# A GRU and a ternary feed-forward block on eight cores: the update gate's sums move to banks of their own, and the token gains move to TensorE

### What is the reference?

```python
def cell(h, x):
    gi = x @ W_ih + b_ih
    gh = h @ W_hh + b_hh
    i_r, i_z, i_n = jnp.split(gi, 3, axis=-1)
    h_r, h_z, h_n = jnp.split(gh, 3, axis=-1)
    r = jax.nn.sigmoid(i_r + h_r)              # reset
    z = jax.nn.sigmoid(i_z + h_z)              # update
    n = jnp.tanh(i_n + r * h_n)                # candidate
    h_new = (1.0 - z) * n + z * h
    return (h_new, h_new)

def _linear_bit(x, w, g):                      # w1, w2 have 2048 outputs, w3 512
    xq = _act_quant(_rmsnorm(x, g))            # round(x * 127 / max|x|), per token
    wq = _ternary_quant(w)                     # round(tanh(w / mean|w|)) * arctanh(mean|w|)
    return jnp.einsum('bsd,od->bso', xq, wq)

hidden = silu(_linear_bit(c, w1, g1)) * _linear_bit(c, w2, g2)    # c: the GRU's states
out = x + _linear_bit(hidden, w3, g3)
```

### Which lines change?

1. The update gate's sums get three banks of their own (update_bank); reset and the recurrent part of the candidate stay in sum_bank. The products, the kept gate sums and their return by put_gates go in two parts, 256 and 128 columns. The bank of the input sums and the bank of the turned rows become one.
2. ScalarE opens reset and update with one sigmoid each. It then makes keep_new = (1 - update) * H_SCALE itself, which VectorE made before without the scale, and stores the update gate's sums; VectorE stores only 256 columns. GpSimd's share_old waits for the update sigmoid.
3. VectorE writes the candidate's product into PSUM and adds from there; share_new is a plain product of two tiles.
4. x_t is loaded in four parts, each before its part of w_ih.
5. The gains g1 and g2: TensorE multiplies the transposed tokens by diagonal matrices, which ScalarE builds in two coarse steps. The copy of the tokens (take_tokens) and the products on VectorE and GpSimd (token_gains) go. Maxima, squares and scaling read PSUM.
6. The root's work on GpSimd goes over two steps for each iteration. In the last pass two fills (matmuls whose result is not used) ahead of put_gates replace three behind it.

```diff
-        sum_bank, x_bank, h_bank, shift_bank = bank[0:3], bank[3:5], bank[5:7], bank[7]
+        sum_bank, update_bank, x_bank, shift_bank = bank[0:3], bank[3:6], bank[6], bank[7]
+        h_bank = x_bank
...
-            sp.dma_start(xT[:, :, :], x_t.rearrange("(k p) n -> p k n", p=P)).then_inc(x_in, 16)
             for k in range(KC):
+                sp.dma_start(xT[:, k, :], x_t[k * P:(k + 1) * P, :]).then_inc(x_in[k], 16)
...
             def share_of_old(t, before):
-                pool.wait_ge(opened_done, t + 1)
+                pool.wait_ge(update_done, t + 1)
...
-                if t == LOG:
-                    first_root()
-                if LOG < t <= LOG + NEWTON:
-                    next_root(t - LOG)
-                if t == GAINS:
-                    token_gains(ffn, 0)
+                if LOG <= t < LOG + 2:
+                    first_root(t > LOG)
+                if LOG + 2 <= t < LOG + 2 * (NEWTON + 1):
+                    next_root((t - LOG) // 2, (t - LOG) % 2)
...
-                for m in range(KC):
-                    pe.matmul(sum_bank[t % RING][tile(m), 0:G3], by_c[:, tile(m)], gates[:, s, 0:G3], start=True,
-                              stop=False, skip_group_check=True)
+                for to, cols, done in ((sum_bank, slice(0, 2 * P), gates_kept), (update_bank, slice(2 * P, G3), update_kept)):
+                    at_least(pe, done, kept)
+                    for m in range(KC):
+                        pe.matmul(to[slot(t)][tile(m), 0:cols.stop - cols.start], by_c[:, tile(m)], gates[:, s, cols],
+                                  start=True, stop=False, skip_group_check=True)
...
                 last.then_inc(S.tok_ps, 1)
+                for i, done in ((0, S.xg_a), (1, S.xg_b)):
+                    for c in range(KC):
+                        last = pe.matmul(bank[GAIN_BANK[j][i]][:, c * P:(c + 1) * P], hist[:, j, c, :], diag[:, i, c, :],
+                                         start=True, stop=True, skip_group_check=True)
+                    last.then_inc(done, 1)
...
-                    products(t, change_hi[:, t % RING, :], whh_hi).then_inc(sums_ps, 1)
+                    products(t, change_hi[:, t % RING, :], whh_hi, False).then_inc(sums_ps, 1)
+                    products(t, change_hi[:, t % RING, :], whh_hi, True).then_inc(update_ps, 1)
...
+                if LAST + 1 < t < MAIN - 1:
+                    fill(sum_bank[slot(t + 1)], 2)
                 if t + 1 < MAIN:
                     put_gates(t + 1, main_count)
...
-                        fill(sum_bank[(t - 1) % RING], 3)
...
-                act.activation(opened[:, :], sums[:, P:G3], ACT.Sigmoid, scale=scale).then_inc(opened_done, 1)
+                act.activation(reset, of_reset, ACT.Sigmoid, scale=scale).then_inc(reset_done, 1)
+                if mode != "blind":
+                    act.wait_ge(update_ps, c.inputs(t))
+                act.activation(update, of_update, ACT.Sigmoid, scale=scale).then_inc(update_done, 1)
+                act.wait_ge(update_done, t + 1)
+                act.activation(keep_new[:, :], update, ACT.Identity, scale=NEG_H, bias=H_SCALE).then_inc(keep_done, 1)
                 act.wait_ge(inner_done, t + 1)
                 act.activation(inner[:, :], inner[:, :], ACT.Tanh).then_inc(cand_done, 1)
+            def keep_update(t, s):
+                act.activation(gates[:, s, quarter(2)], update_bank[slot(t)][:, 0:P], ACT.Identity, scale=INV_C)\
+                    .then_inc(update_kept, 1)
...
-                act.activation(htok[j], bank[TOK_BANK[j]][:, :], ACT.Identity, scale=INV_H).then_inc(S.tok_sb, 1)
...
-                act.activation(scr[:, j, :], htok[j], ACT.Square, accum_out=st[:, j, 0:1]).then_inc(S.ss_done, 1)
+                act.activation(scr[:, j, :], bank[TOK_BANK[j]][:, :], ACT.Square, scale=INV_H, accum_out=st[:, j, 0:1]).then_inc(S.ss_done, 1)
...
-                    dve.scalar_tensor_tensor(out=inner[:, :], in0=sum_bank[t % RING][:, quarter(0)], scalar=INV_C,
+                    dve.scalar_tensor_tensor(out=part, in0=sum_bank[slot(t)][:, quarter(0)], scalar=INV_C,
                                              in1=reset, op0=ALU.mult, op1=ALU.mult).then_inc(inner_a, 1)
                 dve.wait_ge(inner_a, t + 1)
-                dve.tensor_tensor(inner[:, :], inner[:, :], gates[:, s, quarter(3)], ALU.add).then_inc(inner_done, 1)
+                dve.tensor_tensor(inner[:, :], part, gates[:, s, quarter(3)], ALU.add).then_inc(inner_done, 1)
...
-                dve.tensor_scalar(keep_new[:, :], update, -1.0, 1.0, ALU.mult, ALU.add).then_inc(keep_done, 1)
...
-                dve.scalar_tensor_tensor(out=share_new[:, t % 2, :], in0=inner[:, :], scalar=H_SCALE, in1=keep_new[:, :],
-                                         op0=ALU.mult, op1=ALU.mult).then_inc(new_done, 1)
+                dve.tensor_tensor(share_new[:, t % 2, :], inner[:, :], keep_new[:, :], ALU.mult).then_inc(new_done, 1)
...
-                dve.tensor_scalar(gates[:, place(t), 0:G3], sum_bank[t % RING][:, 0:G3], INV_C, None, ALU.mult)\
+                dve.tensor_scalar(gates[:, place(t), 0:2 * P], sum_bank[slot(t)][:, 0:2 * P], INV_C, None, ALU.mult)\
                     .then_inc(gates_kept, 1)
...
-                dve.tensor_tensor(xg[j][:, 0, :], htok[j], g1r, ALU.mult).then_inc(S.xg_a, 1)
...
-                    dve.tensor_reduce(st[:, j, 20 + i:21 + i], xg[j][:, i, :], AX.X, ALU.max,
+                    dve.tensor_reduce(st[:, j, 20 + i:21 + i], bank[GAIN_BANK[j][i]][:, :], AX.X, ALU.max,
                                       apply_absolute_value=True).then_inc(S.xmax_done, 1)
```

More of the change, by code:

```diff
@@ L174, in room @@
             return pool_of[where][:, taken[where] - width:taken[where]]
-        htok = [room(0, OW) for _ in range(NBLK)]
-        ot = htok
+        ot = [room(0, OW) for _ in range(NBLK)]
         xg = [room(0, 2 * OW).rearrange("p (i n) -> p i n", i=2), room(1, 2 * OW).rearrange("p (i n) -> p i n", i=2)]
@@ L185, in gru_ffn_program @@
         raw_in = [sem(f"raw_in{m}") for m in range(LOADS)]
-        small_in, x_in, g_in, xres_in, out_done = (sem(n) for n in ("small_in", "x_in", "g_in", "xres_in", "out_done"))
+        x_in = [sem(f"x_in{k}") for k in range(KC)]
+        small_in, g_in, xres_in, out_done = (sem(n) for n in ("small_in", "g_in", "xres_in", "out_done"))
         const_done, max_done, scales_done, hscale_sb, whh_hi_done, split_done, dve_chain, bias_sb, hn_sb, x_ps, x_sb = (
@@ L248, in x_home @@
         def x_home(i):
-            first = (x_bank[0], x_bank[1], h_bank[0], h_bank[1], sum_bank[2], sum_bank[0], sum_bank[1])
-            return first[i] if i < len(first) else x_bank[i % 2]
+            first = (x_bank, update_bank[0], update_bank[1], sum_bank[0], update_bank[2], sum_bank[2], sum_bank[1])
+            return first[i] if i < len(first) else x_bank
         def x_before(i):
-            return i - 1 if i > TOGETHER + 3 else (i % 2 + 1 if i > TOGETHER + 1 else 0)
+            return i if i > TOGETHER + 2 else (1 if i > TOGETHER + 1 else 0)
         def x_part(t, late_part):
@@ L285, in tanh_pieces, with slot @@
             return pieces([t0 + 1 for t0 in MEAN], t, (AT_ONCE,) * 3)
-        TOK_BANK, XQ_BANK, HIDDEN_BANK, DOWN_BANK = (3, 0), (4, 1), (2, 3), (0, 1)
+        TOK_BANK, GAIN_BANK, XQ_BANK, HIDDEN_BANK, DOWN_BANK = (7, 1), ((0, 3), (2, 3)), (0, 0), (2, 3), (0, 1)
         LAST_N = NBLK * NOC - 1
         TOKENS, GAINS, MAXIMA, SCALES, SCALED, ROUNDED = (LAST + BLK_STEPS + i for i in (1, 2, 3, 4, 5, 6))
+        def slot(t):
+            return t % RING if t < LAST else 1 + t % 2
         def piece(m):
@@ L307, in _ @@
                 if i == 1:
-                    for row, g in ((g1r, g1), (g2r, g2), (g3r, g3)):
-                        sp.dma_start(row[:, :], g.partition_broadcast(P)).then_inc(g_in, 16)
+                    sp.dma_start(g3r[:, :], g3.partition_broadcast(P)).then_inc(g_in, 16)
                 rows = w.shape[0] // P // LOADS
@@ L375, in chain, with first_root @@
                 pool.wait_ge(root_chain, chained[0])
-            def first_root():
+            def first_root(second):
+                if second:
+                    chain(pool.tensor_scalar(at[:, 8, :], at[:, 5, :], -4.0, 15.0, ALU.mult, ALU.add))
+                    chain(pool.tensor_tensor(at[:, 9, :], at[:, 8, :], at[:, 0, :], ALU.mult))
+                    pool.tensor_tensor(at[:, 3, :], at[:, 9, :], at[:, 7, :], ALU.mult).then_inc(root_done, 1)
+                    return
                 pool.wait_ge(mean_sb, 3)
@@ L382, in first_root, with next_root @@
                 chain(pool.tensor_tensor(at[:, 7, :], at[:, 6, :], kconst[:, 7:8].broadcast_to([P, 3]), ALU.pow))
[L383 to L387, removed]
+            def next_root(n, second):
+                if second:
+                    chain(pool.tensor_tensor(at[:, 8, :], at[:, 0, :], at[:, 4, :], ALU.subtract))
```

(88 more changed lines are left out.)

74 lines of the change are left out of this document (33 added, 41 removed).

### What does the profiler show before the change?

How to read it: one execution, slowest core, us unless ns; L and a number is a source line. 1 busy time by engine, 2 the same in 40 slices (tenths; PEclk the granted TensorE clock), 3 DMA queues, 4 the chain that set the end, 5 groups by cost and what they waited for, 6 DMA issues and landing times.

```text
span 286.8 us, 6782 instructions; the slowest of 8 cores (283.6 to 286.8 us)
## 1 busy us (share of the span) xinstructions
PE 196.3 (68%) x2596; PEld 85.4 (30%) x2596; DVE 186.9 (65%) x564; ACT 139.4 (49%) x334; POOL 110.9 (39%) x235
## 2 busy tenths in 40 slices
PE   0299879998975555565655555567596766698792
PEld 0134333343432222222322222322222322334341
DVE  0012688877677777656687786655656776588981
ACT  2004641566235557555355565554545734466940
POOL 0021303333233333345555545344785553258410
PEclk9999999999999999999999999999959979989997
DMA  5999993000003332200003437000000000000001
GB/s 111 340 332 339 343 252 150 2 3 0 3 2 135 125 133 106 95 0 2 5 11 148 148 138 222 1 2 0 3 0 3 0 1 2 0 0 2 0 34 46
DMA packets 6580, 23.23 MB, mean 81 GB/s; under 512 B 512, under 2 KB 904, under 8 KB 5392
## 3 DMA queue, kind: packets, MB, share of 16 engines
q1 hardware_dynamic: 6080, 22.55, 23.9%
q10 hardware_dynamic: 464, 0.22, 0.3%
HBM read 22.24 MB, written 0.52 MB: 79 GB/s over the span
## 4 chain that ended last, share of the span: by engine, by line
DVE 36%; PE 27%; ACT 17%; issue 7%; POOL 5%; DMA 4%; DVEq 1%; SPq 0%; POOLq 0%; ACTq 0%
PE bank L538 13%; PE bank L506 9%; ACT opened L742 6%; DVE share_new L936 6%; DVE inner L924 6%; DVE inner L927 5%; ACT inner L744 5%; DVE change_hi L956 5%; DVE change_flat L952 5%; DMA stage<-w_ih 4%; PE bank L611 3%; DVE whh_lo L999 2%; DVE gates L915 2%; DVE late L1072 1%; PE bank L531 1%
## 5 line engine op out<-in xcount | busy, mean ns | idle before, releaser
L538 PE MATMUL bank<-whh_hi,change_hi 128*32 128x384 f16 x848 | 45.5, 336 | 62.0 <-DVE change_hi L956 62.0
L506 PE MATMUL bank<-stage 128*32 128x384 f32 x512 | 48.1, 510 | 12.2 <-DMA stage<-w_ih 12.2
L742 ACT ACTIVATE opened<-bank,sc 128x256 f32<-128x256 f32 x53 | 25.1, 474 | 57.6 <-PE bank L538 57.6
L341 POOL TENSOR_TENSOR share_old<-opened,hcur 128x128 f32<-128x128 f32 x52 | 25.8, 496 | 69.7 <-ACT opened L742 69.4
L538 PEld LDWEIGHTS bank<-whh_hi,change_hi 128*32 128x32 f16 x848 | 18.5, 97 | 100.1 <-DVE change_hi L956 92.4
L356 POOL TENSOR_TENSOR hcur<-share_new,share_old 128x128 f32<-128x128 f32 x56 | 30.1, 537 | 43.5 <-DVE share_new L936 43.5
L531 PE MATMUL bank<-gates,by_c 128*32 128x384 f32 x424 | 45.2, 504 | 1.6 <-DVE sc L1217 1.6
L744 ACT ACTIVATE inner<-inner 128x128 f32<-128x128 f32 x56 | 17.4, 311 | 46.3 <-DVE inner L927 46.3
L924 DVE SCALAR_TENSOR_TENSOR inner<-bank,sc,opened 128x128 f32<-128x128 f32 x53 | 18.5, 349 | 27.2 <-ACT opened L742 27.1
L861 ACT ACTIVATE raw<-raw,at 128x512 f32<-128x512 f32 x48 | 31.7, 708 | 0.0
L936 DVE SCALAR_TENSOR_TENSOR share_new<-inner,sc,keep_new 128x128 f32<-128x128 f32 x56 | 20.1, 359 | 17.2 <-ACT inner L744 17.1
(11 more groups left out here) (146 smaller groups left out, 252.8 us busy)
## 6 DMA issues: line engine op xcount, KB each, us to landing
raw<-w SPq DMA_DIRECT2D x12, 1024.0 KB, 5.7
stage<-w_ih SPq DMA_DIRECT2D x4, 768.0 KB, 14.2
stage<-w_hh SPq DMA_DIRECT2D x3, 768.0 KB, 18.9
stage<-x_t SPq DMA_DIRECT2D x1, 1024.0 KB, 9.1
gains<-g SPq DMA_DIRECT2D x1, 1024.0 KB, 28.4
stage<-w_hh SPq DMA_DIRECT2D x2, 384.0 KB, 22.2
gains<-g SPq DMA_DIRECT2D x2, 256.0 KB, 26.6
stage<-x_res SPq DMA_DIRECT2D x1, 512.0 KB, 7.1
```

The lines of the kernel that those rows point to most:

```text
L506: return pe.matmul(x_home(i)[tile(j), P:], xT[:, k, tile(place(i))], wih[:, k, j, :], start=(k == 0), stop=(k == KC - 1), skip_group_check ...
L538: last = pe.matmul(sum_bank[t % RING][tile(j), 0:G3], state[:, tile(k)], w[:, k, j, :], start=False, stop=False, skip_group_check=True)
L742: act.activation(opened[:, :], sums[:, P:G3], ACT.Sigmoid, scale=scale).then_inc(opened_done, 1)
```

### How fast was the old version?

| | before |
|---|---|
| median of 3 runs (lowest to highest) | 288.58 us (288.09 to 298.13) |
| profiled execution: its own time | 288.63 us |
| span of its slowest core (of all cores) | 286.8 us (283.6 to 286.8) |
| busy: PE, DVE, ACT, POOL | 196.3, 186.9, 139.4, 110.9 us |
| chain that ended last: DVE, PE, ACT, issue, POOL, DMA | 36%, 27%, 17%, 7%, 5%, 4% |

### Did it help?

Change in run time: -4.4%.

The kernel became faster: the ratio of its time to the time before is 0.9557, with a 95% interval of 0.9495 to 0.9619. Of 288.58 us that is 12.8 us less (288.58 x 0.0443). In many executions of this program, the profiled one after among them, the cores of one die or of both ran at a lower clock and the time was some per cent longer, so only the runs without that are compared, called undisturbed here. After the change these took 274.54, 275.96, 276.16 and 277.51 us. These are lines of the page after, which shows the slowest core, number 4 (clock 0.878): the span, the busy time of each engine, and the chain by engine.

The account below looks back on a forecast made before the run. The 56 dependent steps, a loop through TensorE, ScalarE and VectorE, were taken to bound the kernel. Gains 14.4 - 2 + 2.5 + 1.5 + 1.5 + 1 = 18.9 us gave 270 us, range 263 to 279.

Parts of the forecast that it names:

- The place of the candidate's product in PSUM: VectorE's candidate sum in each step: reading the product from PSUM saves perhaps 0.04 us.
- The four links: Step loop: fewer columns before reset opens, narrower sigmoid, plain share_new and sum from PSUM save 0.46 us a step together.
- The product's earlier end: TensorE in each step: reset and candidate need 256 columns, not 384; the 128 columns are worth about 0.20 us.
- The narrower sigmoid: ScalarE in each step: 0.47 us for 256 columns against 0.31 for a 128-column activation, saving 0.16 us.
- share_new: VectorE in each step: as a plain product it saves 0.06 us, 0.35 against change_flat's 0.29.
- What was to be taken back: Step loop: update sums up to 0.45 us later, GpSimd's part ending about 1.8 us after reset sigmoid's start, overlapping share_new.
- The net 0.30 us a step: Step loop: gain left after what is taken back, 0.30 us in 48 steps, 14.4 us.
- 2 us lost: Five coarse steps and three base steps still making input sums: no gain, about 2 us lost to more small TensorE products.
- the token gains' removal: Steps near 230 us: about 1.5 us return; tail: GpSimd's 1.77 us product and the copy go, another 1.5 us.
- Spreading the root: Four steps from 203.2 to 220.6 us: Newton's chain on GpSimd stretched them by 2.8 us; halved, 2.5 us return.
- the start: Loading x in parts starts TensorE perhaps 2 us earlier; the blind steps' added ScalarE work leaves 1 us.
- The feared loss of clock in the last pass: Fewer fills lower TensorE's clock; with GpSimd as last input, steps 0.15 us longer, about 291 us; slower given 0.03.

### Why the range held and the sum came out too large

The forecast was 270 us with a range of 263 to 279; the undisturbed runs are at 274.5 to 277.5. It had the direction and the main cause, and overrated the gain by about a third: 18.9 us were summed, 12.8 came. That the range held is in part luck. The place of the candidate's product in PSUM was put at 0.04 us a step, and without it the kernel took about 0.99 of the time before, some 285 us, which is outside the range.

**The main cause of the measured outcome** is the shorter loop of a step. The reset gate opens 0.22 us earlier, as its sigmoid no longer waits for the update gate's 128 columns of TensorE's product, and that sigmoid, half as wide, lets VectorE start 0.11 us sooner. With only the reset gate's wait moved back, the steps went from 3.33 us (base pass) and 3.38 (the later passes) to 3.55 and 3.60, and the kernel took 285.4 us. With the sigmoid made as wide as before too, the steps were 3.65 and 3.70 us, as in the kernel before (3.65), and the kernel took 290.1 to 290.4 us. These two undone take the whole gain of the steps away. A third part is needed to keep it: with the candidate's product written to SBUF as before, and all else as changed, a step took 3.55 us, as VectorE's add, the second of its two operations for the candidate, was then stretched beside GpSimd. So the parts don't add up one by one.

**The four links, forecast at 0.46 us together.** The product's earlier end, 0.20 us, was right at 0.22, though it was worked out from eight fp32 products where the recurrent product makes sixteen in f16, and nothing in the forecast says why the two should agree. The narrower sigmoid, 0.16 us, was too high: it was worked out from tanh, which reads SBUF in 0.31 us, and the sigmoid of 128 columns from PSUM takes 0.37. share_new, VectorE's product of the candidate with (1 - update), 0.06 us, came only in the base pass (0.29 us), where GpSimd does not run beside it; in the later passes it stays at 0.35. The product in PSUM, "perhaps 0.04", was the worst sized: the add that reads it took 0.29 us before and 0.29 after, so it gained nothing over the kernel before, but with the product put back into SBUF alone the add took 0.53 us and the kernel lost about 10 us (ratio to before 0.9896 instead of 0.9557). The forecast did not ask what would run beside the add once the gates open at other times: GpSimd's z * h started 0.34 us before the add in the kernel before and starts 0.09 us before it now.

**What was to be taken back.** The update gate's sums were forecast up to 0.45 us behind; they are 0.22 us behind. GpSimd's part ends 1.76 us after the reset sigmoid starts (1.8 forecast), and change_flat starts 0.26 us after that, so the update gate doesn't hold the loop. The net 0.30 us a step was close: 8.59 us over 33 steps are 0.26. The steps from 12 to 45 gave 8.6 of 9.9 us; the nine before them lost 0.5 us, where 0.8 was forecast (0.30 us gained in four base steps, 2 us lost). By its own words the forecast should not have credited three of these four, which it says gain nothing.

**The step that failed** is the claim that the token gains' removal returns 1.5 us in the last pass and another 1.5 in the tail. They were moved, not removed: TensorE now multiplies the tokens by the gains. Around the first token block, its matmuls for this stand ahead of the next step's product for 1.95 us and stretch that step to 4.38 us; with three quarters of them left out it took 3.38. In the tail they delay the feed-forward's gate products, which start 6.69 us after the last transpose (5.94 before the change); with three quarters left out it was 5.56 us, and the tail fell from 41.5 to 40.3 us. The six steps gave 0.56 instead of 3.3 us (1.5 and six times 0.30), the tail 1.04 instead of 1.8 (1.5 and once 0.30).

There was also less to return than 1.5 us. In the kernel before the step with the gains on VectorE and GpSimd took 4.79 us, 1.14 above the plain 3.65; the other stretched step, 4.22 us, holds VectorE's work on the norm, and the change keeps that (4.01 us now). After the change the six steps stand 2.78 us above six plain ones of 3.38: 1.00 from the gain matmuls, 0.63 in the step with VectorE's norm, and 1.15 on GpSimd. This last part was not tried apart and is read from the trace alone. 0.40 of it is the spread root: its longest operation, 0.91 us, delays GpSimd's part of two steps, which then starts just before VectorE's share_new and stretches it (0.55 and 0.52 us instead of 0.35). The other 0.75 is a collision: the root, spread over eight steps, now ends in the step in which GpSimd also starts the token block's norm. Core 6, the root's last operation first:

```profile
217.20 0.26 POOL L403 TENSOR_TENSOR at<-at 128x3 f32<-128x3 f32 x1
...
217.43 0.19 POOL L417 TENSOR_TENSOR st<-st,kconst 128x1 f32<-128x1 f32 x1
...
218.74 0.46 POOL L349 TENSOR_TENSOR share_old<-opened,hcur 128x128 f32<-128x128 f32 x1
...
219.83 0.53 DVE L994 TENSOR_TENSOR change_flat<-share_new,room_a 128x128 f16<-128x128 f32 x1 [0.47 <-POOL room_a L357]
```

The last row shows it: change_flat, the sum on VectorE that closes the step, was released by GpSimd, and that step took 4.13 us (4.12 with three quarters of the gain matmuls left out).

**The other terms.** Spreading the root gave nearly what was forecast in the four steps that held it, which went from 17.17 to 13.93 us, 3.2 of 3.7, but 0.40 us of its cost moved into the next six, as said. The forecast read 2.8 us of stretch there and put all of it down to GpSimd; on the core it read, TensorE's clock was granted at only 0.80 in these steps, and on the one compared here, with 0.90, the stretch was 2.6 us (17.17 - 4 x 3.65). For the start, 1 us was forecast; the medians of the eight cores show 1.2, on the two cores compared 0.46 us were lost. The feared loss of clock in the last pass did not come. On the two cores compared the clock granted to TensorE rose from 0.90 to 1.00 in the four steps and from 0.92 to 0.98 in the tail; on two other undisturbed cores it was 0.93 and 0.97 in the six steps around the first token block, not below the 0.93 of most cores before. How much of the gain is owed to the clock was not measured apart. What stays open is about 1 us between the stretches of single cores and the time, which the slowest core of each run decides; only one execution of each kernel has a trace.

### What carries over to other kernels?

In a loop of dependent steps, look for the operand that the next engine needs first, and give it its own bank, semaphore and instruction; the rest can follow while that engine works, until its own branch becomes the last to arrive. When a branch is moved in time, list what now runs beside each link: here the choice of PSUM or SBUF for one tile, which had made no difference, came to be worth 0.24 us on one operation and about 0.2 us a step. Work that is taken from one engine must be followed to where it lands in the other's program order: a step that waits behind it can lose nearly as much as was saved (here 1.00 of 1.14 us).

### What did the runs show of the hardware that was not expected?

A VectorE operation with both inputs in SBUF is stretched beside a GpSimd operation by an amount that depends on how long before it GpSimd began. All operations here are on tiles of 128x128 in f32. In the changed kernel share_new, a product that takes 0.29 us alone, took 0.55 us when it started 0.06 us after GpSimd (core 6, at 207.32), and 0.35 when it started 0.26 us after. With the candidate's product put back into SBUF, the add of the candidate started 0.08 us after GpSimd and took 0.53. In the kernel before the same add, also from SBUF, started 0.34 us after GpSimd and took its plain 0.29 (core 6):

```profile
182.20 0.46 POOL L341 TENSOR_TENSOR share_old<-opened,hcur 128x128 f32<-128x128 f32 x1 [1.14 <-ACT opened L742]
...
182.54 0.29 DVE L927 TENSOR_TENSOR inner<-inner,gates 128x128 f32<-128x128 f32 x1
```

The first three end 0.61 us after GpSimd's start, as if the operation could begin only about 0.32 us after it (an estimate, 0.61 - 0.29). In the changed kernel, whose add has one input in PSUM, it mostly started 0.09 us after GpSimd and took 0.29 in all 53 steps.

The Trainium skill, "SBUF — State Buffer", section "Who interferes with whom", says that a VectorE instruction with two SBUF inputs contends with a GpSimd instruction that reads SBUF, and that one with at most one SBUF input does not, unless it runs in a mode that takes both of VectorE's ports; the trace agrees, 0.53 against 0.29 us. Its section "SBUF: two separate sides" says that whichever starts first has the shared ports for the whole instruction and the other is fully blocked. Here GpSimd's rows last 0.46 us, and by the estimate above VectorE was free to begin after about 0.32, so the measurement decides; whether GpSimd's row is longer than the time it holds the ports is not shown.
